# Causal attention, two rounds: mask of the row scores moved from TensorE to VectorE, 128-row tiles in the second

## The diff under test

The mask matmuls of the row scores are gone. A mask tile of 128x512 in float32 is zero but for its last 128 columns; in the 8 pieces that cross the diagonal, DVE takes `tensor_tensor_reduce` in the place of `tensor_reduce`: it adds the mask to the scores, takes the maximum, and writes the masked scores to a new tile `kept`. The second attention now gives each head its own 128-row tile: each of the three parts is loaded twice, by a broadcast in the DMA, so that 96 rows carry the scores doubled, and the exponential's scale is halved. Its row scores take the same path on PE as those of the first attention.

```diff
+def on_diagonal(u):
+    qt, k0, width = ROWS[u]
+    return k0 * P + width == (qt + 1) * P
...
-    together = P // (4 * part_rows)
-    tiles = GROUP // together
-    depth = 3 * part_rows
+    copies = L // rows
+    depth = 3 * L
-    stack = [[t.sbuf(f"{name}_{w}{n}", [P, T], F32R) for n in range(SETS * tiles)] for w in "qk"]
+    stack = [[t.sbuf(f"{name}_{w}{n}", [P, T], F32R) for n in range(SETS * GROUP)] for w in "qk"]
+    kept = t.sbuf(f"{name}_kept", [P, BANKS, 512])
...
-                    eng.dma_start(part_of(w, g, h, part * part_rows, part_rows).bitcast(F32),
-                                  qk[w][hl][GROUP * g + h, 0:part_rows, :]).then_inc(loaded[g % SETS][pair], 16)
+                    src = qk[w][hl][GROUP * g + h, 0:rows, :]
+                    if copies > 1:
+                        src = src.unsqueeze(0).to_broadcast([copies, rows, T])
+                    eng.dma_start(part_of(w, g, h, part * L, L).bitcast(F32), src).then_inc(loaded[g % SETS][pair], 16)
...
-                    nc.vector.tensor_reduce(maxima[:, g % 2, h, u:u + 1], ps_r[n % BANKS][:, 0:width], AX.X, ALU.max).then_inc(r_free, 1)
+                    scores, best = ps_r[n % BANKS][:, 0:width], maxima[:, g % 2, h, u:u + 1]
+                    if on_diagonal(u):
+                        nc.vector.tensor_tensor_reduce(kept[:, n % BANKS, 0:width], scores, mask[:, 512 - width:512], 1.0, 3 * MASKED,
+                                                       ALU.add, ALU.max, best).then_inc(r_free, 1)
+                    else:
+                        nc.vector.tensor_reduce(best, scores, AX.X, ALU.max).then_inc(r_free, 1)
...
-                    nc.scalar.activation(prob[:, h, u % KEPT, 0:width], ps_st[s % 3][:, 0:width], ACT.Exp, scale=scale).then_inc(p_ready, 1)
+                    nc.scalar.activation(prob[:, h, u % KEPT, 0:width], ps_st[s % 3][:, 0:width], ACT.Exp, scale=scale / copies).then_inc(p_ready, 1)
...
-                on_diagonal = k0 * P + width == (qt + 1) * P
                 ps = [ps_r[(n + e) % BANKS] for e in range(2)]
...
                 def scores(e):
                     h = 2 * pair + e
                     return nc.tensor.matmul(ps[e][:, 0:width], part_of(0, g, h, 0, depth)[:, qt * P:(qt + 1) * P],
-                                            part_of(1, g, h, 0, depth)[:, k0 * P:k0 * P + width], start=True, stop=not on_diagonal)
-
-                if together == 1:
-                    for e in range(2):
-                        if n + e >= BANKS:
-                            pe.wait_ge(r_free, n + e + 1 - BANKS)
-                        last = scores(e)
-                        if on_diagonal:
-                            last = nc.tensor.matmul(ps[e][:, width - P:width], masks[:, 0], masks[:, 1], start=False, stop=True)
-                        last.then_inc(r_ready, 1)
-                else:
-                    if n >= BANKS:
-                        pe.wait_ge(r_free, n + 2 - BANKS)
-                    last = [scores(e) for e in range(2)]
-                    if on_diagonal:
-                        for half in range(2):
-                            for e in range(2):
-                                own, rows = 2 * (e != half), slice(64 * e, 64 * e + 64)
-                                last[e] = nc.tensor.matmul(ps[e][:, width - P + 64 * half:width], masks[rows, own],
-                                                           masks[rows, own + 1, 64 * half:P], start=False, stop=half == 1)
-                    for e in range(2):
-                        last[e].then_inc(r_ready, 1)
+                                            part_of(1, g, h, 0, depth)[:, k0 * P:k0 * P + width], start=True, stop=True)
+
+                for e in range(2):
+                    if n + e >= BANKS:
+                        pe.wait_ge(r_free, n + e + 1 - BANKS)
+                    scores(e).then_inc(r_ready, 1)
...
-        masks = t.sbuf("masks", [P, 4, P], BF16)
+        mask = t.sbuf("mask", [P, 512])
...
+                nc.gpsimd.affine_select(out=mask[:, 384:512], in_=mask[:, 384:512], compare_op=ALU.is_ge, fill=MASKED, base=0,
                                         pattern=[[-1, P]], channel_multiplier=1)
...
-            attention(nc, Tools(nc, ctx, sems), "a1", cst, masks, qk, vs, 2 * HD, float(L) ** -0.5, os)
+            attention(nc, Tools(nc, ctx, sems), "a1", cst, mask, qk, vs, 2 * HD, float(L) ** -0.5, os)
...
         with ExitStack() as ctx:
-            attention(nc, Tools(nc, ctx, sems), "a2", cst, masks, qk, vs, HD, float(HD) ** -0.5, os, xs)
```

More of the change, by code:

```diff
@@ L1509, in number_events, with attention @@
     return piece, maxima, output
-def attention(nc, t, name, cst, masks, qk, vs, part_rows, scale, os, xs=None):
+def attention(nc, t, name, cst, mask, qk, vs, rows, scale, os, xs=None):
     FILLS = 8
@@ L1547, in attention @@
     event_of_piece, event_of_maxima, event_of_output = number_events()
-    def place_of(g, h):
-        return g % SETS * tiles + h // together, P // together * (h % together)
     def part_of(w, g, h, first, rows):
-        n, base = place_of(g, h)
-        return stack[w][n][base + first:base + first + rows]
+        return stack[w][g % SETS * GROUP + h][first:first + rows]
     def masked_before(g, u):
@@ L1837, in _ @@
             def _(pool):
-                nc.gpsimd.memset(masks[:, :], 0.0).then_inc(masked, 1)
+                nc.gpsimd.memset(mask[:, :], 0.0).then_inc(masked, 1)
                 pool.wait_ge(masked, 1)
[L1841 to L1855, removed]
+                nc.gpsimd.affine_select(out=mask[:, 384:512], in_=mask[:, 384:512], compare_op=ALU.is_ge, fill=MASKED, base=0,
                                         pattern=[[-1, P]], channel_multiplier=1)
@@ L1872, in build @@
         with ExitStack() as ctx:
-            attention(nc, Tools(nc, ctx, sems), "a2", cst, masks, qk, vs, HD, float(HD) ** -0.5, os, xs)
+            attention(nc, Tools(nc, ctx, sems), "a2", cst, mask, qk, vs, HD, float(HD) ** -0.5, os, xs)
         renew_semaphores(nc, sems)
```

## The program it belongs to

```python
# first attention: q_for_k, k_lat, v_lat are [B, H, T, 32]
att = jnp.einsum('bhql,bhkl->bhqk', q_for_k, k_lat) * L ** (-0.5)
att = jnp.where(causal, att, -jnp.inf)
att = softmax(att); y_lat = jnp.einsum('bhqk,bhkl->bhql', att, v_lat)
...
# second attention: q, k, v are [b, H, s, 16]
scores = jnp.einsum('bhqd,bhkd->bhqk', q, k) / jnp.sqrt(hd)
scores = jnp.where(causal, scores, finfo.min)
o = jnp.einsum('bhqk,bhkd->bhqd', softmax(scores), v)
```

## The kernel as it stood

| what | value |
|---|---|
| time, median of 3 runs | 2729.62 us (2727.52 to 2758.27) |
| the profiled execution: its own time / its span | 2742.3 / 2740.6 us |
| busy share: PE, DVE, ACT, POOL | 78%, 58%, 38%, 12% |
| mean granted clock of PE | 0.825 of full speed |

### One profiled run, no edit

One profiled execution on the slowest core, in us unless ns is written; L12 is line 12 of the kernel. 1 busy time (PEld: TensorE's weight loads), 2 busy tenths in 40 slices (PEclk: granted clock), 3 DMA queues, 4 the chain that ended last, 5 costly groups with the idle time before them and its releaser, 6 DMA issues. The chain is left out here.

```text
span 2740.6 us, 46458 instructions
## 1 busy us (share of the span) xinstructions
PE 2140.5 (78%) x14824; PEld 1309.8 (48%) x14825; DVE 1578.1 (58%) x3561; ACT 1050.4 (38%) x2498; POOL 336.5 (12%) x431
## 2 busy tenths in 40 slices
PE   5888299999999676628999999997601999999900
PEld 3444155555555344414444444444501777778800
DVE  3888267777777143317676776643632444444469
ACT  0111026666666411102555665562122333333300
POOL 0000101111111100010111111110065000000062
PEclk9999659999999877765786897786755999999955
DMA  3666735555552245673442333303376111111172
GB/s 114 173 186 176 181 88 117 117 117 117 117 117 64 52 133 155 156 159 62 102 106 68 94 94 65 69 10 88 100 236 219 39 38 38 38 38 38 33 231 80
DMA packets 337243, 289.54 MB, mean 106 GB/s; under 512 B 192160, under 2 KB 286368, under 8 KB 335568
## 3 DMA queue, kind: packets, MB, share of 16 engines
q1 hardware_dynamic: 327120, 256.63, 36.5%
q0 software_dynamic: 8064, 26.42, 2.8%
q10 hardware_dynamic: 1920, 4.72, 0.9%
HBM read 166.88 MB, written 119.54 MB: 105 GB/s over the span
## 5 line engine op out<-in xcount | busy, mean ns | idle before, releaser
L1637 DVE TENSOR_REDUCE a_mx<-a_r 128x1 f32<-128x512 f32 (+3 forms) x1536 | 759.9, 551 | 316.8 <-PE a_r L1723 109.1
L1705 ACT ACTIVATE a_p<-a_st 128x512 f32<-128x512 f32 (+3 forms) x1536 | 680.9, 494 | 527.1 <-PE a_st L1757 514.3
L1757 PE MATMUL a_st<-a_q,a_k 98*128 98x512 f32 (+7 forms) x1536 | 590.0, 447 | 16.0 <-ACT a_p L1705 8.2
L1723 PE MATMUL a_r<-a_k,a_q 48*128 48x512 f32 (+7 forms) x1536 | 493.0, 441 | 121.7 <-DMA a_k<-k_high 93.9
L1757 PEld LDWEIGHTS a_st<-a_q,a_k 98*128 98x128 f32 (+1 forms) x1536 | 298.1, 212 | 272.3 <-ACT a_p L1705 178.8
L1774 PE MATMUL a_o<-a_p,a_v 128*32 128x512 f32 (+3 forms) x3072 | 373.0, 562 | 0.0
L1723 PEld LDWEIGHTS a_r<-a_k,a_q 96*128 96x128 f32 (+1 forms) x1536 | 282.8, 221 | 175.7 <-DMA a_k<-k_high 94.7
L1621 POOL TENSOR_SCALAR_AFFINE_SELECT a_p<-a_p 128x512 f32<-128x512 f32 x256 | 162.3, 634 | 1076.5 <-ACT a_p L1705 1076.5
L1159 PE MATMUL ex_h<-ex_xh,w_high 128*128 128x128 f16 x1152 | 247.2, 226 | 0.2
L1159 PE MATMUL ex_h<-ex_xl,w_high 128*128 128x128 bf16 x1152 | 240.0, 220 | 0.0
L1159 PE MATMUL ex_h<-ex_xh,w_low 128*128 128x128 f16 x1152 | 239.7, 219 | 0.0
(11 more groups left out here) (190 smaller groups left out, 2465.9 us busy)
## 6 DMA issues: line engine op xcount, KB each, us to landing
a_v<-v_rows SPq DMA_DIRECT2D x128, 128.0 KB, 4.5
sw<-w_dram SPq DMA_DIRECT2D x16, 1024.0 KB, 5.8
a_q<-q_high SPq DMA_DIRECT2D x120, 128.0 KB, 4.1
a_k<-k_high SPq DMA_DIRECT2D x120, 128.0 KB, 4.3
sorted_rows<-a_zeros POOLq DMA_DIRECT2D x8, 1152.0 KB, 5.4
ex_xc<-sorted_rows SPq DMA_DIRECT2D x72, 128.0 KB, 2.0
expert_rows<-ex_yc SPq DMA_DIRECT2D x72, 128.0 KB, 1.7
q_high<-lp_out SPq DMA_DIRECT2D x32, 256.0 KB
```

What stands on the lines that cost most here:

```text
L1637: nc.vector.tensor_reduce(maxima[:, g % 2, h, u:u + 1], ps_r[n % BANKS][:, 0:width], AX.X, ALU.max).then_inc(r_free, 1)
L1705: nc.scalar.activation(prob[:, h, u % KEPT, 0:width], ps_st[s % 3][:, 0:width], ACT.Exp, scale=scale).then_inc(p_ready, 1)
L1723: return nc.tensor.matmul(ps[e][:, 0:width], part_of(0, g, h, 0, depth)[:, qt * P:(qt + 1) * P], part_of(1, g, h, 0, depth)[:, k0 * P:k0 * ...
L1757: nc.tensor.matmul(ps_st[s % 3][:, 0:width], part_of(1, g, h, 0, depth + 2)[:, j * P:(j + 1) * P], part_of(0, g, h, 0, depth + 2)[:, q0:q0 ...
```

## Measured

Run time went up by 16.5%.

The changed kernel takes 3174.39 us (3171.15 to 3176.56) against 2732.01 us, a ratio of 1.1651 with a 95% interval of 1.1596 to 1.1707: 442 us more. Executions of the kernel before spread from 2695.76 to 2770.92 us over all its measurements, and the ratios in this document take its faster ones. In the profile the slices are 79.4 us long now; the first attention lies in slices 4 to 11, the second in 14 to 29.

A forecast was written before the change was run, and what follows sets the result against it. It took PE's one queue to bound both attentions, with DVE nearly level behind it. Taking 8 us off the first (to 490) and 80 off the second (570 to 490), 88 in all, gave 2730 to 2640 us, between 2575 and 2715.

The forecast's parts named there:

- The step that failed: Second attention: given the first's 98-row matmuls, its 570 us become what the first then takes, 490; no load cost named.
- The clock: Second attention: slower because its clock falls (0.82, against 0.99); with 98-row score matmuls it should stay near the first's.
- The price on DVE: Row maxima: masking costs about 150 ns more for each of 512 pieces, 77 us per attention, DVE to about 440 of 498.
- The room on PE: Mask matmuls leaving PE: 122 us modelled busy time per attention, 25 to 60 us real room, mostly lost in PSUM-bank waits.
- The other side: Masked maximum costs 340 ns more, DVE bounds both attentions at about 570 us: first loses 72, 2800 us; slower: chance 0.13.
- the chance I gave to a slower one: Whole kernel: 0.13 for slower, beside 0.70 for faster by over 2% and 0.17 for within 2%.
- my sum: Whole kernel: 8 us off the first attention and 80 off the second, 88 in all, 2730 to 2640 us.

## Afterwards

### Why the prediction was wrong

**The main cause is the shape of the load, which I never priced.** The step that failed is this one: I took it that the second attention, with the matmuls of the first, would take the time of the first, and so put its new loads at nothing, without a reason. For PE that step holds; for the loads it doesn't. The load that makes two copies was written with the copies as the outer dimension, two entries. In the trace it keeps a share of 0.13 of the 16 DMA engines busy, 2.1 engines, at 52 GB/s, and the stage's 50.3 MB need 960 us there, in a stage that had taken 684 before. PE waited 527.5 us for its loads and for the row maxima issued behind them, where it had waited 47.3, and the stage took 1165 us.

With the two dimensions swapped, the 16 rows outside and the copies inside, the same bytes ran at 238 GB/s with a share of 1.00, and the kernel took 2608.81 us in place of 3174.39. In that kernel the first attention's loads, which copy nothing, were then read as two interleaved halves: two outer entries made it take 1051 us in place of 551, again at 0.13 and 52 GB/s. Read as four, it took 620 us, at 0.25 and 102 GB/s. So neither the doubled bytes nor the broadcast is slow, but the small number of outer entries: about 26 GB/s for each, at two and at four. It doesn't go on in that proportion: at sixteen it is 238 GB/s, 15 for each.

The Trainium skill has a rule for this number in DMA: Bandwidth & Descriptors. Its section on why a DMA increments its semaphore by 16 has a transfer use the largest number of engines up to 16 that divides the slowest dimension of both sides, and its rules for kernel authors say that "a leading zero-stride broadcast of c copies" confines the transfer to at most c engines. The trace agrees at two entries (0.13 of 16), at four (0.25) and at sixteen (1.00). My prediction left this out.

**The clock: right, once the loads are out of the way.** I said that the second attention was slow because its clock fell, named the few rows that its score matmuls fill as the visible difference, and expected the clock of the first attention. With 128-row tiles and the mask left on PE its clock was 0.91 where it had been 0.74; with the mask moved and the shared tiles left it was 0.67. With both, and the load's dimensions swapped, it ran 551 us after its first loads at 0.96, the same as the first attention. The levels are 1.2 GHz, where the clock reads 0.50, and 2.4 GHz.

In the changed kernel itself the forecast of the clock failed: it was 0.70 over the stage, in which PE kept waiting for transfers. The first attention, its matmuls unchanged, also fell from 0.96 to 0.72 when its loads were slowed in the same way. On the shared tiles no such waits show: in the second attention of the kernel before the clock stood at 0.50 over 40 us of which PE was busy 39.7. That the rows in use, and not another difference of the paired matmuls, are what the clock answers to there was not separated.

**The price on DVE: wrong, and too high.** I put 150 ns more on each of an attention's 512 masked maxima, 77 us in all. DVE's busy time in the first attention went from 410.5 to 411.0 us. The masked maximum takes 684 ns at 512 columns where the plain one takes 685, and the 83 ns read of its result overlaps the next instruction.

**The room on PE: mis-sized.** I put 25 to 60 us an attention on the mask matmuls that leave PE, and since DVE was to eat most of it, I counted 8 us off the first attention. It gained 44 (594 to 550), 86 ns for each of its 512 mask matmuls, inside the 25 to 60 us that I then discounted. For the second attention I counted 80 us off, and with the load's dimensions swapped it took 84 less (684 to 600). The stretches that I compared for it, 498 us of the first attention and 570 of the second, were not the whole stages and not the same work (805 and 860 instructions of DVE); the whole stages took 594 and 684 us.

**The other side.** My strongest way to a slower kernel was a dear masked maximum, at 340 ns more each, with DVE as the bound at about 570 us an attention and the kernel at 2800. Its sum doesn't come out: 512 times 340 ns are 174 us, and with the 368 us that DVE was busy in the first attention's steady stretch of 498 us they make 542. The slower kernel came, at 3174, from a queue that I hadn't looked at, so the chance I gave to a slower one was given for another reason. With the load's dimensions swapped the kernel takes 2608.81 us, inside my range of 2575 to 2715, but not by my sum: I had counted 88 us off and 123 came off, and most of the difference is in the first attention, where 44 us came for the 8 that I had left after DVE's price. The step that made the kernel slower is the loads alone; the price on DVE and the room on PE were wrong on the other side.

### What to carry to other kernels

Price a load by its shape before its bytes: a broadcast put as the outer dimension can hold a transfer to as many DMA engines as there are copies, and the mean DMA share then looks idle (0.19) while two engines are the bound. When PE waits for a tiny transfer, look at what was issued ahead of it on the same queue. A change made of two parts has to be measured in its parts: the mask's move alone came out no faster, the tiles alone, with the load's dimensions swapped, were worth about 1%, with an interval that just reaches no change, and both together, again with the dimensions swapped, about 4%.

### What the runs showed of the hardware

- A queue that drains slowly delays all that is issued behind it: with 24 loads at 52 GB/s issued ahead of them, 4 KB transfers made PE wait 312 us in the second attention; in the first, whose loads were not slowed, PE waited 3.4 us for them.
- A second queue didn't help here: at the start of the changed second attention ScalarE issues loads on its own queue beside SyncE; SyncE's then wait 4.7 us each instead of 2.34, and the total stays at 51 GB/s. The two queues there (packets, MB, share of 16 engines' time, from 1182 to 1204 us, SyncE's first) halve what one had:

```profile
q1 hardware_dynamic: 144, 0.55, 6.2%
q10 hardware_dynamic: 142, 0.55, 6.1%
```

- Taking work from PE need not make it faster: on the shared tiles the second attention took 710 us at a clock of 0.67 without its mask matmuls, and 684 us at 0.74 with them, in one profile of each; over the whole kernel the clock was below that of the kernel before in every execution (at most 0.808, and at least 0.811).
- The maximum with a mask added from SBUF costs DVE the same as the plain maximum, 684 ns (and 685) for 512 columns read from PSUM.
